# Layer 1 of a four-layer image network: the scan's gram matrices from stacked high and low parts, and its turned directions kept as rows and brought into image order by way of DRAM

## Chip, cores and metric

One Trainium2 chip, 8 cores, one launch. The batch has four images; each pair of cores takes one image, one core its upper half of outputs and the other, on turned data, its lower half, so both do all of layers 0 to 2. No core talks to another. The metric is device time in microseconds of the slowest core.

## The reference

```python
# x: [4, 96, 32, 32], four layers:
x = x + L0(_gn(x))      # 3x3 pooling, then a masked quadratic form over channel pairs
x = x + L1(_gn(x))      # the layer that is changed
# layers 2 and 3: attention without softmax and a quantised feed-forward, on tokens

# L1, E = 192 inner channels, 16 states, L = 32*32 positions, four directions k:
xi, z = split(in_proj(x)); xi = silu(depthwise3x3(xi))
xs = [xi by rows, the same reversed, xi by columns, the same reversed]
dlt, b, c = x_proj(xs);  dlt = softplus(dt_proj(dlt) + bias)
phi = exp(-cumsum(dlt * A));  h = phi * cumsum(dlt * b * x / (phi + 1e-12))
y_k = (h . c summed over the 16 states) + Ds_k
y = y_0 + un-reversed y_1 + turned back (y_2 + un-reversed y_3)
u = LayerNorm over channels (y) * z
# then 1x1 conv, 3x3 depthwise conv, 1x1 conv, squeeze and excitation
```

"By columns" is what the kernel calls the turned order (w outside, h inside).

## The kernel before

All cores run the same program. Each engine has one written-out list of instructions, tied to the others by counting semaphores; nothing is scheduled by a tool, so program order and waits are the whole order. Layer 0 fills the first third of the time with a matmul per pair tile (line 570) while SyncE (SP) loads the pair weights and factors; SP's last load is setup data, and after it SP only waits for the final store (`store`, line 430).

**Layer 1.** `layer1_in` makes the input projection, the depthwise convolution and xi. Matmuls at 652 and 653 project xi to `T_b` (16 b rows and 7 rows for dlt per direction) and to c rows, in `pa` and `pb`. In `T_b` and `T_c` partitions 0 to 63 hold the two directions by rows, 64 to 127 the two turned ones; VectorE (DVE) writes the turned half of `T_b` at 1442 and the two halves of c at 1455 (loop step i == 2) and 1457 (i == 6). c goes to two buffers `T_c[0]`, `T_c[1]`, each with the other half zero (GpSimd, POOL, clears them at 1823). ScalarE (ACT) makes two masked copies of `T_b`, `T_bp`, at 1069 (steps i = 4 and 9).

A loop of 16 steps (8 chunks of 128 positions by rows, then 8 turned chunks; PE 676 and 681, ACT 1073 and 1078, DVE 1448 and 1418) makes dlt (`DLT`) and V = dlt * x (`VT`, positions on partitions, two directions a chunk). Then PE line 713 and copies at 1087 and 1472 sum the states over chunks (`HS`), with the gate z (693, 1100) between them.

A flag worked out on the device says whether all decays are negligible. If so (the case timed here), each engine runs `flat_scan`, else `full_scan`, both inside an If with an Else.

**`flat_scan`, 8 steps.** For chunk c PE makes the grams (`gram`, line 728): two matmuls, one per direction b, of 128 columns of `T_bp[b]` with 256 columns of `T_cc` (both buffers of c side by side), so that one bank of `pc` holds direction b by rows and turned. DVE masks them to triangles (`GM`, 1482) and, between, does the small set-up of later layers (`prepare`). PE then makes the turned directions with channels on partitions, in `px`: 752 and 753, three matmuls for channels 0 to 127 and three for 128 to 191, 128 columns each. ACT evicts two chunks at a time and turns them in its write to image order (`y34`, 1107 and 1108). Last, 759 to 761 make the directions by rows with positions on partitions, 192 columns, in `pa` or `pb` (`y_row`). The grams of chunk c+1 are ahead of the products of chunk c. After the loop PE waits for ACT and adds `y34` to all eight `y_row` by matmul with the identity (767, 768), which turns channels back to positions.

**Behind it.** `all_rows` (DVE 1503 to 1527) takes the statistics of the LayerNorm per chunk as `y_tr` counts up, two chunks at a time; ACT (1138 to 1146) and DVE normalise; PE leaves the If (line 939), issues six idle matmuls (944), transposes the normalised rows (`from_rows`, 811 and 812), issues three idle ones (823), and waits for `lm_u` (DVE 1592) to begin the 1x1 convolution (819).

In these lines a float32 matmul leaves two weight loads and two matmul records; one of float32r (line 550) and a transpose leave one each. [1, L] stands for a row of L = 1024 floats, 4 KB.

## Time and profile before

| | us |
|---|---|
| median of 3 runs | 270.7 (269.29 to 270.93) |
| the profiled execution, its own time | 270.39 |
| its span, first to last instruction, slowest core | 268.6 |
| spans of the 8 cores | 267.3 to 268.6 |
| PE busy in the span | 247.4 (92%) |
| DVE / ACT / POOL busy | 175.0 / 84.9 / 47.6 |

The span leaves out 1.8 us that lie around it. All times of rows are us from the span's start, of core 6, except where a row says otherwise. Granted clocks of the cores' TensorE are 0.975 to 0.987 of full speed on average.

### The profile page before, as it was taken

The numbers are of one execution on the slowest core, as the hardware profiler recorded it, in microseconds if no ns is written. First come the engines' busy times: TensorE is split into PE (matmuls) and PEld (weight loads), VectorE is DVE, ScalarE is ACT, GpSimd is POOL, SyncE is SP. The second block draws the span as 40 slices with busy tenths as digits, with TensorE's granted clock in tenths as the row PEclk, the third lists the DMA queues.
The fourth block names the chain that finished last, engine by engine and source line by source line (L and its number), as shares of the span: only waits on it lengthen the run. The fifth ranks groups of instructions, "written<-read, shape, count | busy, mean of one in ns | idle before, by whom it ended". The sixth has DMA issues, their size and how long they took to land.

```text
span 268.6 us, 2835 instructions; the slowest of 8 cores (267.3 to 268.6 us)
## 1 busy us (share of the span) xinstructions
PE 247.4 (92%) x994; PEld 133.1 (50%) x1000; DVE 175.0 (65%) x380; ACT 84.9 (32%) x186; POOL 47.6 (18%) x36
## 2 busy tenths in 40 slices
PE   6779999999999999998999999979999999788782
PEld 2344444444433434455645898866444358336530
DVE  4959957676663559759743434156899747778654
ACT  4333000000003059648735111133674522172112
POOL 5045085780000207500000000000028000000000
PEclk9999999999999999999999999999999999979979
DMA  6986999968680000000000000000000000000001
GB/s 162 263 222 196 249 295 335 309 202 252 174 239 4 0 1 0 0 0 2 0 1 0 2 0 2 2 6 2 0 0 4 0 0 0 0 2 0 1 0 29
DMA packets 5187, 19.88 MB, mean 74 GB/s; under 512 B 848, under 2 KB 1200, under 8 KB 4784
## 3 DMA queue, kind: packets, MB, share of 16 engines
q1 hardware_dynamic: 4944, 19.40, 25.2%
q10 hardware_dynamic: 224, 0.25, 0.3%
q8 instruction: 9, 0.15, 0.2%
q14 instruction: 10, 0.08, 0.1%
HBM read 17.88 MB, written 0.98 MB: 70 GB/s over the span
## 4 chain that ended last, share of the span: by engine, by line
PE 79%; DVE 10%; ACT 3%; DMA 2%; issue 2%; SPq 0%; DVEq 0%; ACTq 0%
PE px L570 23%; PE px L618 9%; PE px L681 4%; PE px L752 3%; PE pc L728 3%; PE pb L713 2%; PE pa L841 2%; PE pc L676 2%; DMA stack<-p_low 2%; PE px L753 1%; PE pa L693 1%; PE pa L516 1%; PE pa L550 1%; PE pb L516 1%; PE px L693 1%
## 5 line engine op out<-in xcount | busy, mean ns | idle before, releaser
L570 PE MATMUL px<-ring,wsym 128*96 128x512 f32 x144 | 64.4, 592 | 0.0
L570 PEld LDWEIGHTS px<-ring,wsym 128*96 128x96 f32 x144 | 23.4, 163 | 32.1 <-issue 28.5
L1391 DVE TENSOR_TENSOR ring<-rep,ring 128x1024 f32<-128x1024 f32 x12 | 15.9, 1329 | 8.0 <-DMA ring<-pool_dram 8.0
L1029 ACT ACTIVATE arena<-pack 128x128 f32<-128x128 f32 x6 | 1.9, 388 | 58.0 <-DMA bkv<-b_kv_dram 58.0
L1411 DVE SCALAR_TENSOR_TENSOR pa<-arena,pack,pa 128x480 f32<-128x480 f32 (+2 forms) x21 | 18.5, 882 | 0.7
L1482 DVE TENSOR_TENSOR ring<-pc,pack 128x512 f32<-128x512 f32 x8 | 5.5, 691 | 14.4 <-PE pc L728 14.4
L516 PE MATMUL pc<-idle 128*128 128x512 bf16 x45 | 12.9, 424 | 1.4 <-POOL idle L1800 1.3
L618 PE MATMUL px<-arena,ring 128*128 128x512 f32 x32 | 13.9, 592 | 0.0
L1391 DVE TENSOR_TENSOR ring<-rep,pc 128x1024 f32<-128x1024 f32 x9 | 10.9, 1217 | 4.0 <-PE px L570 3.5
L1809 POOL TENSOR_TENSOR arena<-arena 128x480 f32<-128x480 f32 (+2 forms) x6 | 8.0, 1341 | 29.3 <-DMA arena<-pairs_dram 17.8
L681 PE MATMUL px<-pack,arena 128*128 128x384 f32 x32 | 13.1, 490 | 0.0
L1838 POOL MEMSET arena<- 128x204 f32 x2 | 0.6, 320 | 66.2 <-PE pb L768 66.1
L1391 DVE TENSOR_TENSOR ring<-rep,pb 128x1024 f32<-128x1024 f32 x8 | 9.5, 1210 | 3.6 <-PE pb L550 2.0
L1845 POOL TENSOR_TENSOR arena<-arena 128x1024 f32<-128x1024 f32 x3 | 7.1, 2365 | 19.9 <-ACT arena L1184 19.7
L618 PE MATMUL px<-arena 128*128 128x512 f32 x24 | 10.6, 596 | 0.0
L752 PE MATMUL px<-ring,arena 128*128 128x128 f32 (+1 forms) x64 | 10.2, 281 | 0.0
L1418 DVE TENSOR_TENSOR arena<-arena 128x384 f32<-128x384 f32 x16 | 8.6, 555 | 2.1 <-ACT arena L1078 1.9
L1814 POOL TENSOR_TENSOR wsym<-wsym,arena 128x480 f32<-128x480 f32 (+2 forms) x5 | 9.7, 1949 | 0.7
L618 PEld LDWEIGHTS px<-arena,ring 128*128 128x128 f32 x32 | 6.1, 189 | 7.7 <-issue 7.7
L1107 ACT ACTIVATE arena<-px 128x256 f32<-128x256 f32 x4 | 2.4, 612 | 23.0 <-PE px L753 23.0
L1472 DVE COPY arena<-pb 16x192 f32<-16x192 f32 x14 | 5.0, 359 | 6.9 <-PE pb L713 6.9
L1391 DVE TENSOR_TENSOR ring<-rep,pa 128x1024 f32<-128x1024 f32 x6 | 7.2, 1219 | 3.3 <-PE px L570 3.3
(312 smaller groups left out, 485.2 us busy)
## 6 DMA issues: line engine op xcount, KB each, us to landing
ring<-pool_dram SPq DMA_DIRECT2D x12, 512.0 KB, 6.9
pack<-pack_dram SPq DMA_DIRECT2D x6, 527.5 KB, 7.0
arena<-pairs_dram SPq DMA_DIRECT2D x3, 960.0 KB, 11.0
arena<-pairs_dram SPq DMA_DIRECT2D x2, 1152.0 KB, 13.2
arena<-pairs_dram SPq DMA_DIRECT2D x1, 1344.0 KB, 16.0
pool_dram<-pooled SPq DMA_DIRECT2D x6, 128.0 KB, 2.7
arena<-pairs_dram SPq DMA_DIRECT2D x1, 576.0 KB, 8.3
stack<-p_high SPq DMA_DIRECT2D x3, 128.0 KB, 3.4
```

The costliest lines, as they stand in the source:

```text
L516: mm(bank, idle[:, 0:128], idle[:, :], start=True, stop=True)
L570: return mm(px[0:C, h * HL:(h + 1) * HL], wsym[0:n, t * C:(t + 1) * C], slot(t, n)[:, h * HL:(h + 1) * HL], start=(t == 0), stop=(t == NPA ...
L618: last = mm(img(px[:, :])[:, 16 * h:16 * h + 16, :], diag[:, n * 128:(n + 1) * 128], pad[:, dy + 16 * h:dy + 16 * h + 16, dx:dx + HW], sta ...
L681: mm(q, chunk(T_b, i % NCH), W["w_dt"][:, 2 * E * turn:2 * E * (turn + 1)], start=True, stop=True) \
L728: last = mm(pc[:, o:o + 2 * CH], chunk(T_bp[b], c), T_cc[:, :, c * CH:(c + 1) * CH], start=True, stop=True)
L752: mm(dst, VT[:, NCH + c, b, e], g[:, b, 1, :], start=(b == 0), stop=False)
L1391: v.tensor_tensor(slot(n), row(rep, block), second, mul).then_inc(ev["pair_pp"], 1)
L1411: own(v.scalar_tensor_tensor(out, src, weight(t), out, mul, add))
L1418: v.tensor_tensor(VT[:, i, :, :], DLT[:, i % 4, :, :], both, mul).then_inc(ev["d_v"], 1)
L1809: g.tensor_tensor(part[2], part[2], part[3], ALU.mult).then_inc(ev["pair_wt"], 1)
L1814: g.tensor_tensor(w_pair, w_pair, part[2], ALU.add).then_inc(ev["wsym_late"], 1)
L1845: g.tensor_tensor(c2_acc[2], c2_acc[2], c2_prod[t % 2], ALU.add).then_inc(ev["tap_add"], 1)
```

## The change

`T_c` becomes one buffer with no zero halves; the masked copies `T_bp` go. ACT writes the rounded (float32r) high part of `T_b` and, once `T_c` is whole, of `T_c`; POOL writes the low parts, whole minus high. SP sends the parts to DRAM and reads them back as stacks: for each direction 64 partitions, (b high, b low) twice against (c high, c high) and (c low, c low). A gram is then one matmul of 64 rows in float32r, 128 columns, whose sum over rows is the product of the full numbers. PE waits for all eight reads before it enters the scan.

`flat_scan` has 16 steps, turned chunks first. Each makes two grams and three float32 matmuls of 192 columns with positions on partitions. Turned chunks go through `px`; ACT evicts two at once to `y_wh`, without turning; SP writes each chunk to DRAM in image order and reads all back as `y_hw` in two transfers, and PE adds them to the chunks by rows with eight identity matmuls, the first four between steps 13 to 15. The six idle matmuls ahead of `from_rows` go; the three behind become six. Chains of semaphores that orders need no more are merged, and buffers move; those lines are left out here.

```diff
-T_cc = ring[:, 0:2 * L].rearrange("p (t l) -> p t l", t=2)
-T_c = [ring[:, 0:L], ring[:, L:2 * L]]
-T_bp = [ring[:, 2 * L:3 * L], ring[:, 3 * L:4 * L]]
+T_c = ring[:, L:2 * L]
+B_split = [rows(5), rows(17.5)]
+C_split = [rows(23), ring[:, 0:L]]
+B_stack = [B_stacks[:, b * L:(b + 1) * L] for b in range(2)]
+C_stack = [C_stacks[:, b * L:(b + 1) * L] for b in range(2)]
...
-GM = ring[:, 5 * L:7 * L].rearrange("p (i d t l) -> p i d t l", i=4, d=2, t=2)
+GM = ring[:, 5 * L:7 * L].rearrange("p (i d l) -> p i d l", i=8, d=2)
 DLT = rows(18.5, 1.5).rearrange("p (i d e) -> p i d e", i=4, d=2)
-y34 = [rows(20), rows(21, 1, EB)]
-y1_all = rows(21)
+y_wh, y_hw = (rows(i, 1.5).rearrange("p (c e) -> p c e", c=NCH) for i in (20, 21.5))
...
+    def split_out(i, ready, count):
+        sp.wait_ge(ev[ready], count)
+        if i < 2:
+            sp.dma_start(split_dram[0, :, i, :], B_split[i]).then_inc(ev["out_rows"], 16)
+        else:
+            twice = C_split[i - 2].rearrange("p (v l) -> p v l", v=1).broadcast_to([128, 2, L])
+            sp.dma_start(split_dram[i - 1], twice).then_inc(ev["out_rows"], 16)
+    def stacks_in(first):
+        def source(first, d):
+            return bass.AP(tensor=split_dram.tensor, offset=(128 * first + Q * d) * 2 * L, ap=[[256 * L * first, 2], [L, 2 * N], [1, L]])
+        sp.wait_ge(ev["out_rows"], 32 * (first + 1))
+        for t in range(2):
+            for b in range(2):
+                dst = (B_stack, C_stack)[first][b]
+                sp.dma_start(dst[64 * t:64 * t + 64, :].bitcast(F32), source(first, 2 * t + b)).then_inc(ev["bc_in"], 16)
+    def turned_rows():
+        for c in range(NCH):
+            sp.wait_ge(ev["w_o"], c // 2 + 1)
+            sp.dma_start(turn_dram[:, 4 * c:4 * c + 4, :].rearrange("h w e -> w h e"), y_wh[:, c, :]).then_inc(ev["out_rows"], 16)
+        sp.wait_ge(ev["out_rows"], 16 * (4 + NCH))
+        by_row = turn_dram.rearrange("(c a) w e -> (a w) c e", c=NCH)
+        for h in range(2):
+            sp.dma_start(y_hw[:, 4 * h:4 * h + 4, :], by_row[:, 4 * h:4 * h + 4, :]).then_inc(ev["y_in"], 16)
...
+    for first in range(2):
+        split_out(2 * first, "bc_hi", first + 1)
+        split_out(2 * first + 1, "bc_lo", first + 1)
+        stacks_in(first)
+    turned_rows()
...
-                pe.wait_ge(ev["x_wh"], 4)
+                pe.wait_ge(ev["x_wh"], 2)
...
-        def gram(c):
-            if c >= 2:
-                pe.wait_ge(ev["w_gm"], c - 1)
+        def gram(j):
+            if j >= 2:
+                pe.wait_ge(ev["w_gm"], j - 1)
+            t, c = 1 - j // NCH, j % NCH
+            g = slice(64 * t, 64 * t + 64)
             for b in range(2):
-                o = c % 2 * HL + b * 2 * CH
-                last = mm(pc[:, o:o + 2 * CH], chunk(T_bp[b], c), T_cc[:, :, c * CH:(c + 1) * CH], start=True, stop=True)
+                o = j % 2 * HL + b * CH
+                last = mm(pc[:, o:o + CH], chunk(B_stack[b], c)[g, :], chunk(C_stack[b], c)[g, :], start=True, stop=True)
             last.then_inc(ev["w_g"], 1)
-        pe.wait_ge(ev["tb_nat"], 4)
+        def chunk_rows(j, y):
+            if j + 1 < TURNS:
+                gram(j + 1)
+            pe.wait_ge(ev["w_gm"], j + 1)
+            t, c = 1 - j // NCH, j % NCH
+            g = slice(64 * t, 64 * t + 64)
+            mm(y, GM[:, j % 8, 0, :], VT[:, t * NCH + c, 0, :], start=(c % 2 == 0), stop=False, skip_group_check=True)
+            mm(y, chunk(T_c, c)[g, :], HS[g, c, :], start=False, stop=False, skip_group_check=True)
+            mm(y, GM[:, j % 8, 1, :], VT[:, t * NCH + c, 1, :], start=False, stop=t == 1, skip_group_check=True).then_inc(ev["w_r"], 1)
+        def add_turned(c):
+            last = mm(y_row(c), KC["k_id"][:, :], y_hw[:, c, :], start=False, stop=True, skip_group_check=True)
+            if c % 2:
+                last.then_inc(ev["y_tr"], 1)
...
         for c in range(NCH):
-            if c + 1 < NCH:
-                gram(c + 1)
-            pe.wait_ge(ev["w_gm"], c + 1)
-            g = GM[:, c % 4]
             if c >= 4:
-                pe.wait_ge(ev["w_o"], c // 2 - 1)
+                if c % 2 == 0:
+                    pe.wait_ge(ev["w_o"], c // 2 - 1)
             elif c in (0, 2):
                 pe.wait_ge(ev["z_sb"], (1, 3)[c // 2])
-            o = c // 2 % 2 * HL + c % 2 * CH
-            for dst, e in ((px[:, o:o + CH], slice(0, 128)), (px[0:EB, o + 256:o + 256 + CH], slice(128, E))):
-                for b in range(2):
-                    mm(dst, VT[:, NCH + c, b, e], g[:, b, 1, :], start=(b == 0), stop=False)
-                last = mm(dst, HS[:, c, e], chunk(T_c[1], c), start=False, stop=True)
-            last.then_inc(ev["w_y"], 1)
-            if c in (0, 2):
-                pe.wait_ge(ev["z_sb"], (2, 4)[c // 2])
-            y = y_row(c)
-            mm(y, g[:, 0, 0, :], VT[:, c, 0, :], start=(c % 2 == 0), stop=False, skip_group_check=True)
-            mm(y, chunk(T_c[0], c), HS[:, c, :], start=False, stop=False, skip_group_check=True)
-            mm(y, g[:, 1, 0, :], VT[:, c, 1, :], start=False, stop=True, skip_group_check=True).then_inc(ev["w_r"], 1)
-        pe.wait_ge(ev["w_o"], NCH // 2)
+            o = c // 2 % 2 * HL + c % 2 * E
+            chunk_rows(c, px[:, o:o + E])
+        pe.wait_ge(ev["z_sb"], 4)
         for c in range(NCH):
-            y = y_row(c)
-            mm(y[:, 0:128], chunk(y34[0], c), KC["k_id"][:, :], start=False, stop=True, skip_group_check=True)
-            last = mm(y[:, 128:E], chunk(y1_all, c), KC["k_id"][:, 0:EB], start=False, stop=True, skip_group_check=True)
-            if c % 2:
-                last.then_inc(ev["y_tr"], 1)
+            chunk_rows(NCH + c, y_row(c))
+            if c == 5:
+                pe.wait_ge(ev["y_in"], 32)
+            if c in (5, 6):
+                add_turned(2 * c - 10)
+                add_turned(2 * c - 9)
+        for c in range(4, NCH):
+            add_turned(c)
...
-        keep_warm(3, pa[:, HL:L])
+        keep_warm(6, pa[:, HL:L])
...
         pe.wait_ge(ev["flag"], 2)
+        pe.wait_ge(ev["bc_in"], 128)
         flat = pe.value_load(flag_i[0:1, 0:1], min_val=0, max_val=1)
...
         pe.wait_ge(ev["z_sb"], 4)
-        keep_warm(6, px[:, HL:L])
         from_rows(range(0, 2), 0)
...
-            if i in (4, 9):
+            if i in (3, 9):
                 act.wait_ge(ev["tb_nat"], 2)
                 act.wait_ge(ev["tb_wh"], 1)
-                b = i // 8
-                fn(T_bp[b], T_b, ACT.Copy, scale=KC["k_mark"][:, 2 + b:3 + b]).then_inc(ev["tb_nat"], 1)
+                if i == 9:
+                    act.wait_ge(ev["tc_sb"], 2)
+                fn((B_split, C_split)[i // 8][0].bitcast(F32R), (T_b, T_c)[i // 8], ACT.Copy).then_inc(ev["bc_hi"], 1)
...
         for c in range(1, NCH, 2):
-            act.wait_ge(ev["w_y"], c + 1)
-            o, w0 = c // 2 % 2 * HL, (c - 1) * 4
-            fn(wh(y34[0])[:, w0:w0 + 8, :], px[:, o:o + 2 * CH].rearrange("p (w h) -> p w h", h=HW), ACT.Copy)
-            fn(wh(y34[1])[:, w0:w0 + 8, :], px[0:EB, o + 256:o + 256 + 2 * CH].rearrange("p (w h) -> p w h", h=HW), ACT.Copy) \
-                .then_inc(ev["w_o"], 1)
+            act.wait_ge(ev["w_r"], c + 1)
+            o = c // 2 % 2 * HL
+            fn(y_wh[:, c - 1:c + 1, :], px[:, o:o + 2 * E].rearrange("p (c e) -> p c e", c=2), ACT.Copy).then_inc(ev["w_o"], 1)
...
                 dve.wait_ge(ev["proj"], 4)
-                dve.wait_ge(ev["x_wh"], 2)
-                v.tensor_scalar(T_c[0][0:64, :], pb[0:64, :], KC["k_mark"][0:64, 1:2], None, add).then_inc(ev["tc_sb"], 1)
+                v.tensor_scalar(T_c[0:64, :], pb[0:64, :], KC["k_mark"][0:64, 1:2], None, add).then_inc(ev["tc_sb"], 1)
             if i == 6:
-                v.tensor_scalar(T_c[1][64:128, :].rearrange("p (w h) -> p h w", h=HW), img(pb[64:128, :]), KC["k_mark"][64:128, 1:2],
+                v.tensor_scalar(T_c[64:128, :].rearrange("p (w h) -> p h w", h=HW), img(pb[64:128, :]), KC["k_mark"][64:128, 1:2],
                                 None, add).then_inc(ev["tc_sb"], 1)
...
-        for c in range(NCH):
-            dve.wait_ge(ev["w_g"], c + 1)
-            if c >= 4:
-                dve.wait_ge(ev["w_r"], c - 3)
-            o = c % 2 * HL
-            v.tensor_tensor(GM[:, c % 4], pc[:, o:o + HL].rearrange("p (d t l) -> p d t l", d=2, t=2),
-                            KC["k_tri"][:, :].rearrange("p (d t l) -> p d t l", d=2, t=1).broadcast_to([128, 2, 2, CH]),
-                            mul).then_inc(ev["w_gm"], 1)
-            if c:
-                for _ in range(4):
+        for j in range(TURNS):
+            dve.wait_ge(ev["w_g"], j + 1)
+            if j >= 8:
+                dve.wait_ge(ev["w_r"], j - 7)
+            o = j % 2 * HL
+            v.tensor_tensor(GM[:, j % 8, :, :], pc[:, o:o + 2 * CH].rearrange("p (d l) -> p d l", d=2),
+                            KC["k_tri"][:, :].rearrange("p (d l) -> p d l", d=2), mul).then_inc(ev["w_gm"], 1)
+            if j:
+                for _ in range(2):
                     next(steps, None)
...
-    for t in T_c:
-        g.memset(t, 0.0).then_inc(ev["x_wh"], 1)
...
+    for i, (whole, (high, low)) in enumerate(((T_b, B_split), (T_c, C_split))):
+        pool.wait_ge(ev["bc_hi"], i + 1)
+        g.tensor_tensor(low.bitcast(F32R), whole, high, ALU.subtract).then_inc(ev["bc_lo"], 1)
...
+    turn = nc.dram_tensor("turn_dram", (HW, HW, E), F32, kind="Internal").ap()
+    parts = nc.dram_tensor("split_dram", (3, 128, 2, L), F32, kind="Internal").ap()
```

## Rows read from the trace of the kernel before

**Rows 1.** The profile's page, first line and busy time of the engines.

```profile
span 268.6 us, 2835 instructions; the slowest of 8 cores (267.3 to 268.6 us)
PE 247.4 (92%) x994; PEld 133.1 (50%) x1000; DVE 175.0 (65%) x380; ACT 84.9 (32%) x186; POOL 47.6 (18%) x36
```

**Rows 2.** Timeline, PE: start, duration of the group, line, operands, count of records.

```profile
147.29 1.99 PE L728 MATMUL pc<-ring 128*128 128x256 f32 x8
...
151.94 1.03 PE L728 MATMUL pc<-ring 128*128 128x256 f32 x4
152.81 0.61 PE L752 MATMUL px<-ring,arena 128*128 128x128 f32 x4
...
154.37 0.59 PE L759 MATMUL pa<-arena,ring 128*128 128x192 f32 x2
154.80 0.49 PE L760 MATMUL pa<-arena,ring 128*128 128x192 f32 x2
155.12 0.49 PE L761 MATMUL pa<-arena,ring 128*128 128x192 f32 x2
...
175.73 0.49 PE L767 MATMUL pa<-pack,arena 128*128 128x128 f32 x2
...
179.18 0.33 PE L768 MATMUL pb<-pack,arena 128*128 128x64 f32 x2
...
182.49 0.27 PE L811 MATMUL pc<-pack,arena 128*128 128x128 f32 x1
182.60 0.27 PE L812 MATMUL px<-pack,arena 128*64 128x128 f32 x1
```

**Rows 3.** Chain that ended last, 175 to 185 us: start, duration, what.

```profile
177.56 0.18 PE pa L768 x2
...
181.41 1.24 PE px L516 x5
...
184.71 0.48 PE pa L819
```

**Rows 4.** Timeline, PE of core 3: the first work behind its If.

```profile
178.03 0.33 PE L768 MATMUL pb<-pack,arena 128*128 128x64 f32 x2
180.26 1.47 PE L516 MATMUL px<-idle 128*128 128x512 bf16 x6 [1.89 <-issue]
```

**Rows 5.** Timelines, ACT and DVE, in the loop that makes V and in the scan.

```profile
117.27 0.49 ACT L1078 ACTIVATE arena<-px 128x384 f32<-128x384 f32 x1 [0.26 <-PE px L681]
...
120.67 1.14 ACT L1069 ACTIVATE ring<-arena,pack 128x1024 f32<-128x1024 f32 x1
...
125.99 1.14 ACT L1069 ACTIVATE ring<-arena,pack 128x1024 f32<-128x1024 f32 x1
...
123.72 1.99 DVE L1457 TENSOR_SCALAR ring<-pb,pack 64x1024 f32<-64x1024 f32 x1
...
148.46 0.69 DVE L1482 TENSOR_TENSOR ring<-pc,pack 128x512 f32<-128x512 f32 x1 [1.47 <-PE pc L728]
```

**Rows 6.** Timeline, POOL: an operation on two whole buffers of 1024 columns.

```profile
199.93 2.36 POOL L1845 TENSOR_TENSOR arena<-arena 128x1024 f32<-128x1024 f32 x1 [19.66 <-ACT arena L1184]
```

**Rows 7.** DMA: the page's queue line and issues (KB each, us to landing), and an issue on SP.

```profile
q1 hardware_dynamic: 4944, 19.40, 25.2%
...
ring<-pool_dram SPq DMA_DIRECT2D x12, 512.0 KB, 6.9
...
pool_dram<-pooled SPq DMA_DIRECT2D x6, 128.0 KB, 2.7
...
14.22 0.61 SPq L449 DMA_DIRECT2D stack<-p_high  x1
```

**Rows 8.** Stretches: busy us by engine, granted clock, DMA share of 16 engines, GB/s.

```profile
43.50:44.00 0.50, 0.50 (x3) 0.23 (x2) 0.50 (x1) 0.00 (x0) 0.49 (x1) 1.00 1.06 438
...
236.00:240.00 4.00, 3.65 (x13) 1.50 (x13) 2.13 (x7) 3.08 (x7) 0.00 (x0) 0.69 0.01 4
240.00:244.00 4.00, 3.94 (x18) 1.79 (x17) 3.74 (x12) 2.35 (x5) 0.00 (x0) 0.89 0.00 0
```

More of the change, by code:

```diff
@@ L260, in four_layers @@
         x0 = sb("x0", [C, L])
+        with ExitStack() as under:
+            C_stacks = under.enter_context(nc.sbuf_tensor("C_stacks", [128, 2 * L], F32R))
+            under.enter_context(nc.sbuf_tensor("rep_and_T_c", [128, 5 * L], F32))
+            B_stacks = under.enter_context(nc.sbuf_tensor("B_stacks", [128, 2 * L], F32R))
         rep = sb("rep", [128, 4 * L])
@@ L980, in token_scale @@
                 act.wait_ge(ev["a_ve"], 2 * k + "ab".index(g) + 1)
-                own_c(fn(ln_rs, ln_var, ACT.Ln))
+                own(fn(ln_rs, ln_var, ACT.Ln))
                 fn(ln_rs, ln_rs, ACT.Exp, scale=-0.5).then_inc(ev[g + "_rs"], 1)
@@ L1254, in layer1 @@
                     full_scan()
-                first_rows(own_a)
+                first_rows(own)
                 layer1_out()
@@ L1316, in token_statistics @@
                 n = 4 * len(which)
-                own_c(last)
+                own(last)
                 for c in range(n):
                     last = v.bn_aggr(out=mv[:, c, :], in_=st[:, 6 * c:6 * c + 6])
-                own_c(last)
+                own(last)
                 v.tensor_scalar(ln_var, mv[:, :, 1], LN_EPS, None, add).then_inc(ev[done], 1)
@@ L1697, in feed_forward @@
                     dve.wait_ge(ev["dn16"], k * 2 + h + 1)
-                    own_c(v.tensor_scalar(y16[:, cs], y16[:, cs], dcol(D_B2Q + i - 2, C), None, add))
+                    own(v.tensor_scalar(y16[:, cs], y16[:, cs], dcol(D_B2Q + i - 2, C), None, add))
                     v.tensor_tensor(xb[:, cs], xb[:, cs], y16[:, cs], add).then_inc(ev["fo"], 1)
```

31 lines of the change are left out of this document (15 added, 16 removed).

## Prediction, on record before the changed kernel ran

> **What bounds the kernel now.** I read the page's head first, then PE's timeline from 147 to 185 us, the chain of waits there, and what the other engines and the DMA queue do beside it. PE is busy 92% of the span of 268.6 us [rows 1], so what a stage costs is what PE does in it, unless a wait comes in. The scan is PE alone: it begins at 147.29, a step takes 3.5 us (grams 151.94 to 152.81, six products of 128 columns to 154.37, three of 192 columns, 0.43 for the first and 0.32 for a next one, so 1.08 in all), and the adds begin at 175.73 [rows 2]. DVE's product of a step takes 0.69 us [rows 5] and hides. Behind the scan the end is set by a chain: the fourth chunk is complete at 177.74, the idle matmuls run at 181.41, the transposes at 182.49, and the convolution starts at 184.71 [rows 2, 3]. In these 5.2 us from PE's last add (179.51) two parts are PE's own: on core 3 the idle matmuls start 1.89 us after the last add with nothing that they waited for, which I read as leaving the If, and they take 1.2 us ahead of the transposes [rows 3, 4]. The DMA queue has nothing to do in this stage.
>
> **The change part by part, if every transfer came in time.**
>
> Removed from PE: 28.4 us of loop and 3.8 us of adds (16 of them), 32.2 us from 147.29 to 179.5.
>
> Added: sixteen steps. Three products of 192 columns are 1.08 [rows 2]. Two grams of 128 columns, in one pass: the nearest row is the transpose, also one record of 128 columns with a weight load of its own, at 0.11 from start to start (182.49 to 182.60) [rows 2]. Below, 128 columns at 2.4 GHz are 0.05; above, a float32 product of 128 columns is 1.56 / 6 = 0.26. I take 0.11: one pass is what float32r is for, and weights must be loaded. A step is 0.22 + 1.08 = 1.30, sixteen are 20.8. The ends are -1.9 and +4.8 us for all 32 grams. Eight adds of 192 columns at 0.325 are 2.6. The first product waits for the first gram, its mask and the way back, 1.0 as now. Sum 24.4 instead of 32.2: 7.8 us less.
>
> DVE: sixteen products of 256 columns. 0.69 us is for 512 [rows 5]; half the columns make 0.35 to 0.69, I take 0.42. With two small steps of 0.2 that is 0.8 in a step of 1.3: hidden. With no cover it would be PE's wait, up to 0.1 to 0.3 us in the steps that convert weights. ACT's four evictions of 384 columns cost about 0.5 each [rows 5] and have 2.6 us each: hidden.
>
> The way of the turned chunks: first product at 148.3, the eighth chunk complete at 148.3 + 7 x 1.30 + 1.08 = 158.5, evicted at 159.1. SP issues the last two of eight writes, 0.6 us each [rows 7]. A write of 128 KB lands after 2.7 us [rows 7]; these have 96 KB but in pieces of 768 bytes, I allow 3.5: 163.3. The two reads have 384 KB each; a 512 KB load takes 6.9 us with the queue full [rows 7], I take 4 with an empty one, and 0.6 for the second issue: 167.9. PE reaches this wait after six chunks by rows, at 158.5 + 6 x 1.30 = 166.3. So 1.6 us of wait; between 0 and 5, by 2.7 and 6.9 us as the ends of both legs. Behind the waiting instruction stand the last two chunks and all adds, 5.3 us, and for these wait DVE's statistics.
>
> Behind the scan: the idle matmuls ahead of the transposes go (-1.2), the If's end stays (1.9). But DVE now makes its last mask just after PE's wait (about 1.6 us later), then leaves the If as well, and so starts the statistics some 3.5 us after the wait; the chain from the fourth chunk to the convolution is 184.71 - 177.74 = 7.0, less 0.6 as two chunks are then already complete. PE would be ready 9.3 us after the wait, the chain 9.9: convolution at 167.9 + 9.9 = 177.8, against 184.7. The six idle matmuls behind the transposes lie beside that chain and cost 0 (0.6 if it is faster than I think). This is -6.9 us.
>
> Ahead of the scan: ACT's two copies of 1.14 us [rows 5] become two of the same length, one moved from step 4 to 3: 0. POOL's clears go, off the path: 0. POOL's two subtractions of 2.36 us [rows 6] run beside the loop that makes V; if they held up DVE over their whole length it would be +1 to +2, if not 0. I take 0.
>
> **The way of the stacks,** on which all hangs. PE waits for all eight reads before the scan, and everything later is queued behind that wait. The high part of b is ready at about 120.9 (ACT, step 3), the low part at 123.3; SP's write of it lands 4 us later, 127.3. Then four reads of 256 KB. The high part of c waits for DVE's write of c, done at 125.71, and is ready at 127.13, where the second copy ends now [rows 5]; its low part at 129.5. Two writes of 1 MB, four more reads of 256 KB, 1.05 million bytes in each four.
>
> How long a read takes depends on how many of the 16 DMA engines share it. In the half microsecond from 43.5 all 16 moved 438 GB/s at a share of 1.06, so one moves 438 / (1.06 x 16) = 25.8 GB/s; over the whole run, in competition, 19.40 MB / (0.252 x 268.6 us x 16) = 17.9 GB/s [rows 1, 7, 8]. By all 16, four reads take 2.5 us of issues (four at 0.6) and some 3 us: b is in at 133, the writes of c land at 134.5, and c is in at about 141. That is 6 us ahead of 147.3, hidden. Each transfer of the kernel before has an outermost count of 32, 96 or 128 on both sides, so all could be dealt out 16 ways by whole outer rows. These reads are the first whose source has the outermost count 2 (the pair of repeats, then 32 rows, then 1024 floats). If the transfer is cut along the outermost dimension, only two engines work, and if each transfer takes the first two, all eight reads go through the same two. No row shows such a shape. Of the two ends I take this one, since an even cut of whole outer rows is all that the shapes so far need.
>
> The Trainium skill says the same of it (DMA: Bandwidth & Descriptors, section "Why a DMA increments its semaphore by 16 and not by 1"): the number of engines is the largest, at most 16, that divides the slowest dimension above 1 of both sides, and on the hardware queues it is the lowest-numbered ones; here 2. No run here shows it yet.
>
> The price: each of two engines has 524,288 bytes per four reads, 20.3 us at 25.8 GB/s; 2.4 us per hand-over (2.7 for a write less its own 0.3 of data). Reads of b: 127.3 + 2.4 + 20.3 = 150.0. The two writes of c, 131,072 bytes an engine, were queued behind them on these two: 5.1, so 155.1. Reads of c: 2.4 + 20.3, 177.8; with the last signals 178.5. PE would have gone on at 147.3: a wait of 31.2. After so long a pause I add one low spell of the clock; the one from 236 to 244 lost (1 - 0.69) x 4 + (1 - 0.89) x 4 = 1.7 us [rows 8].
>
> The same page (section "Specifications") gives about 27 GiB/s for one engine; by that figure the three legs would be 5 us shorter.
>
> **Sum,** against the profiled execution's own 270.4 us (0.3 below the median of the runs, 270.7): 270.4 - 6.9 + 31.2 + 1.7 = 296.4. At 17.9 GB/s the legs cost 65.9 instead of 45.7 us, 316.6; if the writes of c don't queue, 291.
>
> **The rivals.**
>
> A, the other side, faster: the reads of the stacks are hidden. One mechanism decides: the spread of a read over DMA engines. With 16, or with two that differ from one transfer to the next (131,072 bytes in 5.1 us, side by side), c is in before 147.3. For it: nearly 18 us from the last low part (129.5) to the scan (147.3), and an empty DMA queue. Against it: the outermost count of 2. Time: 270.4 - 6.9 = 263.5; from 260 with the lower ends of grams and wait to 268.5 with four-pass grams. It turns slower from where the stacks are in later than 147.3 + 6.9 = 154.2.
>
> B, the stacks are hidden but the turned rows aren't: a write of 768-byte pieces with an outermost count of 4 and a full read take twice what I allow, 7 and 8 us. The wait grows from 1.6 to 9.1 us, with a low spell of the clock behind it (1.7): 263.5 + 7.5 + 1.7 = 272.7, no change. For it: 768-byte pieces in both legs. Against it: only 0.75 MB each way in an empty queue.
>
> C, the change doesn't do what it says: float32r grams of 128 columns take four passes. Then A is 268.5 and the forecast 301. Rows give no case of so few columns; a smaller one, inside the ranges.
>
> **How the numbers follow.** Forecast (two engines) 0.62, its own range 288 to 306. A 0.31, B 0.05, a stack wait of a few us in between 0.02. Faster by over 1% are nearly all of A: 0.31. Within 1%, which is about what a measurement of this kernel can tell from no change: 0.05. Slower by over 1%: 0.64. The range must reach A to hold 8 in 10: from 261 (leaves out 0.05 of A's side) to 304 (leaves out about 0.1 of the forecast's).
>
> **What would show it.** Right: PE idle from 147 to about 178, released by a read of the stacks; stack reads that land 20 us after issue, DMA share near 2/16 = 0.12 with some 50 GB/s; steps of 1.3 us in the scan; a wait of 1 to 2 us at step 13; convolution 30.5 us after the scan's start. Wrong: reads that land in under 8 us (then A, all terms of the scan unchanged); a gram of 0.26 us (C); a second long wait at step 13 (B); a scan that is ready later than 147.3 for POOL's sake.

## The result, and the profile after

The changed kernel takes 328.4 us (median of 4 runs, 328.0 to 329.6), the kernel before in the same job 270.5: ratio 1.216, 95% interval 1.211 to 1.221. Slower, as forecast, but by 58 us where 26 were forecast, and outside the range. All eight cores are alike (spans 323.0 to 326.7 us). In some executions, whatever the kernel, the cores of one die have a lower clock and are some per cent later; ratios leave these out.

The page after, first line, busy times, the granted clock in 40 slices and the chain by engine (before: [rows 1]):

```profile
span 326.7 us, 2740 instructions; the slowest of 8 cores (323.0 to 326.7 us)
...
PE 276.7 (85%) x933; PEld 142.4 (44%) x933; DVE 179.6 (55%) x388; ACT 82.7 (25%) x182; POOL 50.5 (15%) x36
...
PEclk9999999999999999997555555555589999995996
...
PE 66%; DMA 13%; DVE 8%; SPq 4%; ACT 2%; issue 1%; POOL 1%; DVEq 0%; ACTq 0%
```

PE has 29 us more of busy time though it has 61 instructions fewer, and the clock is at half (1.2 GHz) for eleven slices of 8.2 us. DMA is 13% of the chain. PE's timeline (core 4, as are all rows of after) shows both parts; it answers to [rows 2]:

```profile
147.56 0.43 PE L734 MATMUL px<-arena,pack 96*64 96x128 f32 x2
178.74 1.10 PE L771 MATMUL pc<-C_stacks,B_stacks 64*128 64x128 f32 x4 [30.75 <-issue]
...
182.74 0.69 PE L771 MATMUL pc<-C_stacks,B_stacks 64*128 64x128 f32 x2
183.36 1.01 PE L781 MATMUL px<-arena,ring 128*128 128x192 f32 x2
184.29 1.01 PE L782 MATMUL px<-arena,ring 64*128 64x192 f32 x2
185.23 1.01 PE L783 MATMUL px<-arena,ring 128*128 128x192 f32 x2
186.17 0.69 PE L771 MATMUL pc<-C_stacks,B_stacks 64*128 64x128 f32 x2
```

The grams begin at 178.74 after 30.75 us of nothing. Then a step takes 3.43 us (182.74 to 186.17) where 1.30 was forecast. The two grams are one pass (x2 for two), so rival C is out. "Issue" is the wait on a semaphore that the view couldn't name; SP's timeline and the chain of waits (start, duration, what) name it:

```profile
154.10 5.16 SPq L499 DMA_DIRECT2D C_stacks<-split_dram  x4
```

```profile
135.72 18.37 DMA split_dram<-ring
155.76 21.83 DMA C_stacks<-split_dram
177.59 1.15 issue
```

The write of c's low part was issued at 135.72 and landed at 154.09, and the reads of c took till 177.6. Stretches (length, PE busy, granted clock, DMA share, GB/s; before: [rows 8]):

```profile
147.00:170.00 23.00, 0.99 (x8) 0.57 0.12 45
...
184.00:226.00 42.00, 42.00 (x100) 0.50 0.13 39
...
238.40:241.00 2.60, 2.14 (x15) 0.86 0.00 0
```

In the pause 0.12 of 16 engines work, that is two. In the scan PE is busy in 42.00 of 42.00 us and the clock stays at 0.50; it rises behind the scan only. The convolution (line 864) starts at 241.25, 62.5 us after the scan's start, where 30.5 was forecast. This difference, 32.0 us, is all of the miss (328.4 - 296.4). So the experiments ask why the scan stays at 1.2 GHz, and what the pause has to do with it.

### The profile page after: what moved, and what is told of

It reads as the page before. It is cut to its first block, busy times and chain, and to the rows that moved or that the text cites. A ratio compares the mean times of both kernels' runs of the same rounds, so it can differ in the third digit from the quotient of the medians.

```text
span 326.7 us, 2740 instructions; the slowest of 8 cores (323.0 to 326.7 us)
## 1 busy us (share of the span) xinstructions
PE 276.7 (85%) x933; PEld 142.4 (44%) x933; DVE 179.6 (55%) x388; ACT 82.7 (25%) x182; POOL 50.5 (15%) x36
## 4 chain that ended last, share of the span: by engine, by line
PE 66%; DMA 13%; DVE 8%; SPq 4%; ACT 2%; issue 1%; POOL 1%; DVEq 0%; ACTq 0%
PE px L611 19%; PE px L659 7%; DMA C_stacks<-split_dram 7%; DMA split_dram<-ring 6%; PE pc L771 3%; PE px L781 2%; PE px L783 2%; PE px L782 2%; SPq L488 2%; SPq L499 2%; PE pa L886 2%; PE pa L783 1%; PE pb L783 1%; PE pa L781 1%; PE pb L782 1%
## 5 line engine op out<-in xcount | busy, mean ns | idle before, releaser
L1524 DVE TENSOR_TENSOR ring<-pc,pack 128x256 f32<-128x256 f32 x16 | 6.8, 425 | 71.6 <-PE pc L771 66.4
L771 PE MATMUL pc<-C_stacks,B_stacks 64*128 64x128 f32 x32 | 10.7, 440 | 30.7 <-issue 30.7
L771 PEld LDWEIGHTS pc<-C_stacks,B_stacks 64*128 64x128 f32 x32 | 7.9, 311 | 37.1 <-issue 37.1
L557 PE MATMUL pc<-idle 128*128 128x512 bf16 x46 | 15.3, 478 | 1.3 <-POOL idle L1841 1.3
L1151 ACT ACTIVATE arena<-px 128x384 f32<-128x384 f32 x4 | 2.0, 490 | 56.3 <-PE px L783 56.3
L1461 DVE TENSOR_TENSOR arena<-arena 128x384 f32<-128x384 f32 x16 | 12.4, 797 | 1.0 <-ACT arena L1122 1.0
L1869 POOL TENSOR_TENSOR arena<-arena 128x1024 f32<-128x1024 f32 x2 | 4.7, 2363 | 42.5 <-ACT arena L1090 42.4
L717 PE MATMUL pc<-pack,arena 128*128 128x128 f32 x48 | 8.1, 276 | 2.8 <-DVE arena L1491 2.8
L717 PEld LDWEIGHTS pc<-pack,arena 128*128 128x128 f32 x48 | 5.9, 140 | 9.2 <-DVE arena L1491 5.2
L1888 POOL TENSOR_TENSOR arena<-arena 128x1024 f32<-128x1024 f32 x3 | 7.1, 2362 | 17.6 <-ACT arena L1228 17.3
```

The source lines that it names most:

```text
L557: mm(bank, idle[:, 0:128], idle[:, :], start=True, stop=True)
L717: last = pe.transpose(p[:, o:o + 128], x, KC["k_id"][:, :])
L771: last = mm(pc[:, o:o + CH], chunk(B_stack[b], c)[g, :], chunk(C_stack[b], c)[g, :], start=True, stop=True)
L1461: v.tensor_tensor(VT[:, i, :, :], DLT[:, i % 4, :, :], both, mul).then_inc(ev["d_v"], 1)
```

## The experiments

The kernel before was timed beside each group of kernels (medians 270.3 to 270.7). The "Theory" of e1_spread joins what the prediction says of the reads to the low clock that a pause brings. e9_order_idle and e13_blocks speak of reads over four engines. The trace of e1_spread, whose reads they share in shape, has more: while c's reads run (core 4, 140 to 143 us) the DMA share is 0.96 to 1.19, which is all 16.

**Is it the shape of the reads?** Each read in two, of 32 outer rows on both sides:

```diff
-    return bass.AP(tensor=split_dram.tensor, offset=..., ap=[[256 * L * first, 2], [L, 2 * N], [1, L]])
+    return bass.AP(tensor=split_dram.tensor, offset=... + 256 * L * first * v, ap=[[L, 2 * N], [1, L]])
...
-    sp.dma_start(dst[64 * t:64 * t + 64, :].bitcast(F32), source(first, 2 * t + b)).then_inc(ev["bc_in"], 16)
+    for v in range(2):
+        o = 64 * t + 32 * v
+        sp.dma_start(dst[o:o + 32, :].bitcast(F32), source(first, 2 * t + b, v)).then_inc(ev["bc_in"], 16)
```

> Each of the eight reads of the stacks becomes two reads of 32 partitions from 32 rows of DRAM, so that the outermost count is 32 on both sides. Theory (the two-engine reads made the pause, the pause made the low clock, the scan itself is cheaper): the last read lands near 141 us, PE doesn't pause before the scan, the clock stays at 1.00, a step of the scan is 1.30 us, and the time is about 265.5 us (263.5 as predicted for this case, and 2 us for the loop that makes V, which POOL's two subtractions lengthened in the changed kernel). Rival 1 (the reads are slow for another cause: the same DRAM rows read twice, or DRAM written just before): the pause stays, over 320. Rival 2 (the changed scan keeps the clock low by itself, with or without a pause): no pause, but steps of 3.4 us, about 298.

Four runs: 273.3 and 273.9, and 293.8 and 294.3, in which one or three cores lose their clock. The pause is gone: reads of c are issued at 138.3 and the scan starts at 148.84. But even with the clock at 1.00 it isn't faster than before. PE's timeline, core 4:

```profile
151.36 0.43 PE L773 MATMUL pc<-C_stacks,B_stacks 64*128 64x128 f32 x2
151.72 0.59 PE L783 MATMUL px<-arena,ring 128*128 128x192 f32 x2
152.25 0.59 PE L784 MATMUL px<-arena,ring 64*128 64x192 f32 x2
152.76 0.59 PE L785 MATMUL px<-arena,ring 128*128 128x192 f32 x2
153.29 0.43 PE L773 MATMUL pc<-C_stacks,B_stacks 64*128 64x128 f32 x2
```

A step is 1.93 us. The products are 0.52 apart, not 0.325 as between products of 128 rows [rows 2]: the step changes four times between 64 and 128 rows, and (1.93 - 1.20) / 4 = 0.18 us each, by the step of e6_rows128 below.

**Is it the pause?** 144 idle matmuls ahead of the wait; 20 behind it:

```diff
+    keep_warm(144)
     pe.wait_ge(ev["bc_in"], 128)
```

> The changed kernel with 144 idle bf16 matmuls of 512 columns (31 us at full clock) issued before the wait for the stacks; the reads stay as they are. Theory (the clock fell because PE stood idle, and only the low clock makes the scan slow): the pause still ends near 178.7 us, the clock is 1.00 through pause and scan, a step is 1.30 us instead of 3.43, and the time is 328.4 - 16 x 2.1 = 294 to 297, which is the recorded forecast. Rival (the clock falls in the scan because of what the scan does): the clock is at 1.00 to 178.7 and at 0.50 some us later, time above 315.

```diff
     pe.wait_ge(ev["bc_in"], 128)
+    keep_warm(20)
```

> The changed kernel with 20 idle bf16 matmuls of 512 columns after the wait for the stacks, ahead of the scan. Theory (after a pause dense idle matmuls end the low spell, which the scan's short float32 products don't): 5 to 9 us for the idle matmuls, then the scan at full clock, 20.8 instead of 54.8 us: 328.4 + 7 - 33 = about 302. Rival (the low clock lasts for its own time, whatever PE does): 8.6 us on top, 337.

e2_warm_pause took 326.6 and 327.6, but seven of its cores have spans of 300.8 to 303.1 with a mean clock of 0.978 to 0.985, and one 324.8. Stretches of that one, core 7:

```profile
140.00:178.00 38.00, 38.00 (x200) 1.00 0.19 68
178.00:190.00 12.00, 11.71 (x41) 0.73 0.06 18
190.00:210.00 20.00, 20.00 (x47) 0.50 0.10 28
```

It came into the scan (180.4) at full clock, with no pause, and lost it inside, at 183.3. The pause isn't needed for that, but it makes it the rule: the other seven kept the clock, and with the pause all eight lost it. Those seven missed the expected 294 to 297, as their step is 1.93 and not 1.30. In e3_wake (311.7 and 309.7, ratio 1.149) idle matmuls of 128 rows bring the clock back on all cores, and the scan keeps it (PE's timeline, core 1; products 0.52 apart):

```profile
180.11 5.83 PE L557 MATMUL pc<-idle 128*128 128x512 bf16 x20 [30.58 <-DMA C_stacks<-split_dram]
...
186.83 0.59 PE L781 MATMUL px<-arena,ring 128*128 128x192 f32 x2 [0.29 <-DVE ring L1525]
```

**Would the old scan have come back from such a pause?** The kernel before with ten reads of outermost count 2 into unused buffers, PE waiting for them:

```diff
+    for n, dst in enumerate(free):
+        sp.dma_start(dst, bass.AP(tensor=pool_dram.tensor, offset=n * 16 * L, ap=[[0, 2], [L, 32], [1, L]])).then_inc(ev["opposite_in"], 16)
...
     pe.wait_ge(ev["flag"], 2)
+    pe.wait_ge(ev["opposite_in"], 208)
```

> The kernel before, with ten reads of the shape of the changed kernel's (outermost count 2, 64 partitions, 256 KB) into unused buffers once both masked copies are made, and PE waiting for them before its scan. Theory: each takes 5.1 us of the same two engines, so all are in about 52 us after 127, near 180; DMA share 0.12. PE pauses 32 us, and then the clock: if any scan of short float32 products stays at the low clock after a pause, the old scan of 28.4 us takes over 57 and the time is 270.5 + 32 + 30 to 50 = 332 to 352. Rival (only the changed scan, with its grams of 64 rows, fails to raise the clock): one low spell of some us, 304 to 308.

308.2 and 309.9 us (ratio 1.143, 1.137 to 1.148). The pause is 36.11 us, the share 0.13, so reads of this shape are slow in the old kernel too. And the clock comes back some 4 us into the scan, which begins at 183.47 (core 3, stretches):

```profile
184.00:188.00 4.00, 4.00 (x15) 0.60 0.02 4
188.00:192.00 4.00, 4.00 (x28) 1.00 0.00 0
```

So behind the old scan's kind of work a pause costs little more than itself (core 3's span is 38.5 us longer than before, for a pause of 36.1), near what the forecast gave it. What keeps the clock down afterwards is the content of the new scan.

**Changes of rows, or rows left idle?** First with the fast reads: C's product moved next to the grams, two changes a step instead of four; and all products on 128 rows (this sums both turns in the grams and in C's product), no change:

```diff
+    mm(y, chunk(T_c, c)[g, :], HS[g, c, :], start=(c % 2 == 0), stop=False, skip_group_check=True)
     pe.wait_ge(ev["w_gm"], j + 1)
-    mm(y, GM[:, j % 8, 0, :], VT[:, t * NCH + c, 0, :], start=(c % 2 == 0), stop=False, skip_group_check=True)
-    mm(y, chunk(T_c, c)[g, :], HS[g, c, :], start=False, stop=False, skip_group_check=True)
+    mm(y, GM[:, j % 8, 0, :], VT[:, t * NCH + c, 0, :], start=False, stop=False, skip_group_check=True)
```

> e1_spread with the product of T_c (64 rows) moved next to the grams (64 rows), ahead of the wait for the mask, so that a step changes between 64 and 128 rows twice instead of four times. Theory (each change costs about 0.16 us, since the weights of the next matmul aren't loaded beside the running one: e1's step is 1.93 us against the 1.30 of the forecast): a step of 1.60, 5.3 us less than e1's undisturbed runs, 268 us, and fewer cores that fall to the low clock. Rival (the products are slow for where their operands lie, or grams of 64 rows are slow by themselves): 1.93 as before, 273.

```diff
-    last = mm(pc[:, o:o + CH], chunk(B_stack[b], c)[g, :], chunk(C_stack[b], c)[g, :], start=True, stop=True)
+    last = mm(pc[:, o:o + CH], chunk(B_stack[b], c), chunk(C_stack[b], c), start=True, stop=True)
...
-    mm(y, chunk(T_c, c)[g, :], HS[g, c, :], start=False, stop=False, skip_group_check=True)
+    mm(y, chunk(T_c, c), HS[:, c, :], start=False, stop=False, skip_group_check=True)
```

> e1_spread with all 128 rows in every gram and in the product of T_c; each then sums both turns, so this part of layer 1 is changed, and the kernel serves for its time alone. Theory (the change of rows is the cost): no 64-row matmul is left in the scan, a step is 1.30 to 1.35 us, the scan takes 9 to 10 us less than in e1, 264 to 265 us, and no core falls to the low clock in the scan. Rival (float32r grams of 128 columns, or DVE's mask in time, set the step): above 1.6.

e5_order: 272.0 us, ratio 1.006 (1.002 to 1.010); step 1.59 as expected, but the run missed 268. PE now waits for the turned rows (1.28 us on core 1, 2.34 on core 3), and behind that wait the clock is at 0.50 for the last two steps and most of the adds (core 3):

```profile
172.56 0.92 PE L789 MATMUL pa<-arena,pack 128*128 128x192 f32 x4 [2.34 <-DMA arena<-turn_dram]
```

So it is on cores 1, 3, 6 and 7, which wait for 1.28 to 2.34 us; cores 0, 2 and 4, which wait for 0.22 to 0.98 us, keep the clock or all but keep it, and so does core 5 with 1.41. e6_rows128: 268.9, ratio 0.993 (0.990 to 0.996), where 264 to 265 were expected. Its step is 1.20 (core 6):

```profile
151.10 0.47 PE L773 MATMUL pc<-C_stacks,B_stacks 128*128 128x128 f32 x2
...
152.30 0.47 PE L773 MATMUL pc<-C_stacks,B_stacks 128*128 128x128 f32 x2
```

Its wait for the turned rows is 3.39 us (core 3) where the prediction had 1.6, also with a low spell behind it, but one of some 3 us: the products are back at 0.325 from 173.96.

The same 128 rows with the slow reads and their pause:

> The changed kernel with its slow reads and its pause, and all 128 rows in every gram and in the product of T_c (the same change of the computation as in e6). Theory (a scan of 64-row and 128-row matmuls in turn doesn't bring the clock back, one of 128 rows does, as the old scan did after the same pause): the pause ends near 178.7 us, one low spell of some 4 us, then steps of 1.3: 328.4 - 31 = 296 to 300 us, the recorded forecast. Rival (it is something else in the changed scan, such as its 128-column grams or the DMAs beside it): the clock stays at 0.50, over 315.

302.4 us, ratio 1.118 (1.114 to 1.122), over its 296 to 300 but far from the rival's 315. Stretches, core 5:

```profile
186.00:190.00 4.00, 4.00 (x26) 0.91 0.14 41
190.00:200.00 10.00, 10.00 (x70) 1.00 0.22 66
```

Same pause, and 26 us less than the change: the clock is back in 6 us. These two edits to the rows give and take the long low spell. They do two things at once, though, so two kernels take them apart. e15 keeps the 64 rows and has no change within a turn (it leaves out half of the sums over the masked grams):

```diff
-    mm(y, GM[:, j % 8, 0, :], VT[:, t * NCH + c, 0, :], start=(c % 2 == 0), ...)
+    mm(y, GM[g, j % 8, 0, :], VT[g, t * NCH + c, 0, :], start=(c % 2 == 0), ...)
-    mm(y, GM[:, j % 8, 1, :], VT[:, t * NCH + c, 1, :], start=False, ...)
+    mm(y, GM[g, j % 8, 1, :], VT[g, t * NCH + c, 1, :], start=False, ...)
```

> The changed kernel with its slow reads and its pause of 31 us, and the products with the masked grams summed over 64 rows too, so that every product of the scan uses the same 64 rows within a turn and no rows change (this leaves out half of those sums). Theory 1, the change of rows keeps the clock at 0.50: without changes it is back at 1.00 within 5 us of the scan's start, and the run takes 300 to 306 us. Theory 2, half of the array at work is too little: the clock stays at 0.50 through the scan, with a step of about 2.35 us, and the run takes 318 to 324 us.

e16 is e8 with a tiny idle product of 64 rows ahead of the grams and ahead of C's product:

```diff
+    mm(pc[:, j % 2 * HL:j % 2 * HL + 16], idle[0:64, 0:128], idle[0:64, 0:16], start=True, stop=True)
...
+    mm(y[:, 0:16], idle[0:64, 0:128], idle[0:64, 0:16], start=False, stop=False, skip_group_check=True)
```

> As e8_rows128_slow_reads (all products on 128 rows, which sums both turns; pause of 31 us; 302.4 us), with two idle bf16 products of 16 columns on 64 rows in each step, one ahead of the grams and one ahead of C's product, so that the rows change four times a step while the work of the 128 rows stays. Theory 1, the changes keep the clock down: 0.50 through the scan, steps of over 3 us, 323 to 333 us. Theory 2, they cost only their own time: the clock is back at 1.00 within 6 us, step 1.9 us, and the run takes 310 to 316 us.

e15: 312.7 us (ratio 1.157). Core 0, the timeline of PE and a stretch late in the scan:

```profile
181.24 0.77 PE L771 MATMUL pc<-C_stacks,B_stacks 64*128 64x128 f32 x2
181.82 0.94 PE L781 MATMUL px<-arena,ring 64*128 64x192 f32 x2
182.56 0.84 PE L782 MATMUL px<-arena,ring 64*128 64x192 f32 x2
183.20 0.84 PE L783 MATMUL px<-arena,ring 64*128 64x192 f32 x2
183.59 0.77 PE L771 MATMUL pc<-C_stacks,B_stacks 64*128 64x128 f32 x2
```

```profile
210.00:220.00 10.00, 10.00 (x29) 0.50 0.02 5
```

e16: 325.7 us (ratio 1.205), steps of 3.19 us. Core 0 likewise:

```profile
183.69 0.19 PE L769 MATMUL pc<-idle 64*128 64x16 bf16 x1
183.81 0.69 PE L772 MATMUL pc<-C_stacks,B_stacks 128*128 128x128 f32 x2
184.30 0.95 PE L782 MATMUL px<-arena,ring 128*128 128x192 f32 x2
185.18 0.19 PE L783 MATMUL px<-idle 64*128 64x16 bf16 x1
185.30 1.01 PE L784 MATMUL px<-arena,ring 128*128 128x192 f32 x2
186.10 0.85 PE L785 MATMUL px<-arena,ring 128*128 128x192 f32 x2
186.88 0.19 PE L769 MATMUL pc<-idle 64*128 64x16 bf16 x1
```

```profile
210.00:220.00 10.00, 10.00 (x32) 0.50 0.30 84
```

Each alone is enough. With 64 rows and no change the clock stays at 0.50 through the scan (theory 2 of e15, its time below what it gave) and rises behind the adds, which are of 128 rows; with all rows at work and the changes put in it stays low till the adds too (theory 1 of e16). Neither theory was the whole: I had taken them for rivals. In e15 a step is 2.35 us, as in e8 before its clock rises: without changes products of 192 columns are 0.64 apart at 0.50 and 0.325 at 1.00, with 64 rows as with 128. The changes cost time of their own, 0.8 of e16's 3.19.

**Work in the gaps of the scan.** Idle bf16 products of 128 columns and 128 rows behind C's product, on top of e5_order: two a step (e9), or with the subtractions on DVE and idle ones ahead of the wait two (e10) or five (e11); and five with the slow reads (e12). e7 has the subtractions on DVE alone.

```diff
-    g.tensor_tensor(low.bitcast(F32R), whole, high, ALU.subtract).then_inc(ev["bc_lo"], 1)
...
+    if i in (5, 11):
+        v.tensor_tensor((B_split, C_split)[n][1].bitcast(F32R), (T_b, T_c)[n], (B_split, C_split)[n][0], sub).then_inc(ev["bc_lo"], 1)
```

> e5_order with the two subtractions that make the low parts on DVE (steps 5 and 11 of the loop that makes V) instead of POOL. Theory (POOL's subtraction stops DVE's products of two SBUF operands for its 2.4 us; DVE itself needs about 1.2 us for it): the loop that makes V is 1 to 2 us shorter than in e5, 266 to 267 us. Rival (DVE is the loop's bound, its own subtraction costs as much as POOL's hold): same as e5.

```diff
+    for _ in range(2):
+        mm(spare, idle[:, 0:128], idle[:, 0:128], start=False, stop=False, skip_group_check=True)
     pe.wait_ge(ev["w_gm"], j + 1)
```

> As e5_order (reads over four engines, C's product next to the grams), and behind C's product in each step two idle bf16 products of 128 columns on all 128 rows, into spare columns of the same bank. Theory 1, the new scan keeps too little of the array at work between its changes of rows, so that the clock leaves its upper level: with the two idle products the granted clock is 1.00 through the scan on all cores, the step is 1.59 + 2 x 0.06 = 1.70 us, and the run takes 268 to 270 us where e5_order took 272. Theory 2, the clock of the scan hangs on the changes of rows alone, and these stay: some cores fall to 0.50 to 0.7 in the scan as before, and the run takes 272 to 275 us.

> As e7_order_dve (both subtractions on DVE), with two idle bf16 products a step, and twelve idle ones of 512 columns ahead of PE's wait for the stacks. Theory 1: no core falls in the scan; the undisturbed cores of e7_order_dve had spans of 263 to 266, so 264 to 267 us for the run, below the kernel before (270.5). Theory 2: cores fall to the lower level at the start of the scan as in e7_order_dve, and the run takes 280 to 290 us.

> The changed kernel with its reads as they are (outermost count 2, pause of 31 us), C's product next to the grams and five idle products in each step. The row changes stay. Theory 1, the clock comes back when the array has work beside the 64-row products: the clock is 1.00 within 10 us of the scan's start, step 1.9 from there, and the run takes 303 to 312 us. Theory 2, the row changes hold the clock at 0.50: steps of over 3 us to the end and 325 to 335 us.

e7 took 289.3 us, a miss: five cores have spans of 264.2 to 266.1, but three sit near 285, whose clock falls within some 2 us of the scan's start and stays at 0.50 till its end. These three, cores 4, 6 and 7, are the ones on which PE had to wait for the stacks (1.41, 1.13 and 1.19 us); the five others came to the scan without a wait. As in e5, the fall goes with a wait ahead of it; that the wait is its cause wasn't tried alone. e9: 272.5 (ratio 1.008); e10: 272.2 (1.006, 1.003 to 1.009); e11: 273.7 (1.010). Their clock is 1.00 from 150 to 170 us on all eight cores, so no core of the profiled runs is like e7's three, but one of e10's twelve runs has two that are (295.9 us). The times expected of them (268 to 270, 264 to 267, and 267 to 270 for e11) aren't there; e9's time is that of its theory 2, its clock in the scan that of theory 1. In e10 and e11 the twelve idle matmuls ahead of the wait take 2.76 us themselves and put the start of the scan back to 149.22 (e10, core 3; 147.89 in e5), so they also replaced the wait: which of the two sets of idle work kept the clock isn't shown. e12: 323.4 us, between its theories. Its clock comes back within the scan, but late (core 0, stretches):

```profile
202.00:206.00 4.00, 4.00 (x18) 0.57 0.16 50
206.00:210.00 4.00, 4.00 (x29) 1.00 0.16 46
```

Cores 1, 2, 4 and 7 are like it. On 3, 5 and 6 the clock is back at 228 only, right behind the first adds, which are of 128 rows. So work of the whole array between the changes helped on five cores, after some 26 us of scan, and on three it didn't.

**A complete scan with no change of rows.** Both directions of a turn stand in one stack of 128 rows, C's in blocks with zeros beside them, so that one product of 256 columns gives both grams; the states lie in two buffers with zeros for the other turn.

```diff
-    for b in range(2):
-        o = j % 2 * HL + b * CH
-        last = mm(pc[:, o:o + CH], chunk(B_stack[b], c)[g, :], chunk(C_stack[b], c)[g, :], start=True, stop=True)
-    last.then_inc(ev["w_g"], 1)
+    o = j % 2 * HL
+    mm(pc[:, o:o + 2 * CH], chunk(B_stack[t], c), C_blocks[:, t, c, :, :], start=True, stop=True).then_inc(ev["w_g"], 1)
...
-    mm(y, chunk(T_c, c)[g, :], HS[g, c, :], ...)
+    mm(y, chunk(T_c, c), HS[t][:, c, :], ...)
```

> The scan of the change with the same result and every product on all 128 rows: both directions of a turn stand in one stack of 128 rows, C's in blocks with zeros beside them, so that one gram of 256 columns makes both, and the states lie in two buffers with zeros for the other turn. Reads over four engines. Theory 1 (what costs is the change of rows, in time and in clock): step 1.0 to 1.2 us as in e6_rows128 (1.20), clock 1.00 through the scan on all cores, 266 to 269 us. Theory 2 (the zeroing on GpSimd and the shorter runs of C's reads, 512 bytes, take back what the scan gives): the scan starts after 152 instead of 149 and the run takes 270 to 273 us.

> As e13_blocks, with the two subtractions on DVE and idle products in front of PE's waits for the stacks (twelve) and for the turned rows (thirty short ones). Theory 1: the loop for V is 2 us shorter, no low-clock spell behind the waits, 262 to 266 us, faster than the kernel before by 1.5 to 3%. Theory 2: the turned rows' transfer and DVE's own chain set the end, so that nothing is won over e13_blocks: within 1 us of it.

e13_blocks takes 268.1 us, ratio 0.991 (0.989 to 0.993): faster than the kernel before, if by under 1%. e14, with DVE's subtractions and idle products in the waits, 268.2 (0.992), its theory 2; here too the idle matmuls put the scan's start back (149.2 on the mean of the cores, 148.4 in e13). PE's timeline of e13, core 0:

```profile
150.49 0.41 PE L773 MATMUL pc<-C_stacks,B_stacks 128*128 128x256 f32 x1
...
151.59 0.42 PE L773 MATMUL pc<-C_stacks,B_stacks 128*128 128x256 f32 x1
...
167.99 1.65 PE L788 MATMUL pa<-arena,pack 128*128 128x192 f32 x4 [4.08 <-DMA arena<-turn_dram]
```

A step is 1.10 us, 0.2 under the forecast, so PE is at the turned rows' wait by 163.9 and stands there for 4.08 us, and 168 to 172 has a clock of 0.64. What the faster scan gains goes into the wait for this transfer; no run made the transfer itself faster.

## Why the prediction was wrong, by its own steps

**Right.** The way of the stacks, on which all hung. Pause 30.75 us (forecast 31.2), its end at 178.74 (178.5); c's writes landing at 154.1 behind b's reads (155.1); a share of 0.12 at 45 GB/s (0.12, some 50). In e1_spread each read is two, with 32 outer rows for the 2, and the pause goes. The Trainium skill's rule ("DMA: Bandwidth & Descriptors", section "Why a DMA increments its semaphore by 16 and not by 1") is borne out by both: here two engines, the same two for queued transfers. The high and low parts in one pass held as well (C fell). Rival A, the reads hidden, fell as an outcome; and e1_spread shows that its price, 263.5, was wrong too: 273.3. Of this, 7.2 us are the scan and some 2 us the loop ahead of it (both below).

**The step that failed** is the last of the way of the stacks: "After so long a pause I add one low spell of the clock", 1.7 us. The spell lasted from the pause to the end of the scan. I took its price from two stretches far behind the old scan [rows 8], where PE runs matmuls of 512 columns on 96 or 128 rows, and gave it to a scan in which three of five products use 64 rows. e4 and e8 show that the step holds for full rows (back within 4 to 6 us), e15 and e16 that it fails for half of them and for changing ones. In the change the spell cost 24.8 us by the split that follows.

**The term that was mis-sized:** the step of 1.30 us, by rows of 128 [rows 2] for a list that changes rows four times. At full clock it is 1.93. The miss of 32.0 us splits by e1_spread, core 4, where the same scan has a clock of 1.00: from scan to convolution 148.84 to 186.52, 37.7 us, so 7.2 over the forecast's 30.5 at full clock, and 62.5 - 37.7 = 24.8 for the clock. The 7.2 are fourteen steps at 0.63 more, 8.8, less the wait of 1.6 us that didn't come. From that wait's place to the convolution e1_spread takes 10.2 us (176.35 to 186.52) and e6_rows128 as much (169.02 to 179.21, core 3), 9.9 in the forecast.

**Smaller ones.** POOL's subtractions, taken as 0: the timeline of DVE (and of POOL) shows products for V beside one and without:

```profile
119.32 3.13 DVE L1461 TENSOR_TENSOR arena<-arena 128x384 f32<-128x384 f32 x2
...
122.72 1.01 DVE L1461 TENSOR_TENSOR arena<-arena 128x384 f32<-128x384 f32 x2
...
119.22 2.35 POOL L1877 TENSOR_TENSOR arena<-arena 128x1024 fp32r<-128x1024 f32 x1 [7.31 <-ACT arena L1113]
```

One subtraction holds a pair of products up by 2.1 us. The last product ahead of the scan starts 2.0 us later than in the kernel before on the mean of the eight cores (148.06 against 146.02; the cores differ, from 0.4 to 4.0), which is the upper end that the prediction named. In the change this is hidden in the pause; in e1_spread it counts. With the subtractions on DVE, 1.21 us each, the same product starts at 146.82 on the mean (e7; 148.12 in e5), so 1.3 us come back. On core 3 alone nothing shows (the scan starts at 147.80 and 147.89). The wait for the turned rows never came in the change, as its scan was slow; where steps are 1.1 to 1.2 us it is 2.2 to 4.9 over the cores (e6, e13), inside its bounds of 0 to 5, and brings the low spell that the prediction had given to B alone. The chain behind the scan (DVE late out of the If) came out near its size, but wasn't tried by itself.

What stays open: what the clock goes by. The runs say which streams bring it back here, not how much work of which rows would do; and why it is lost within the scan on some cores and not on others wasn't settled: e7's three cores had waited before, core 7 of e2 had not, and of e1's slower runs there is no trace. Changes of rows alone don't take the clock down: ahead of the scan products of 96 and 128 rows take turns, and the clock is 1.00 there (e1_spread, core 4, 138 to 148 us).

## What to carry to other kernels

Before a stage gets matmuls of fewer rows, look what stands beside them: price each change of rows (0.18 us here), and if anything ahead can make PE wait, price the whole stage at 1.2 GHz, since the clock may not come back. Padding with zeros to 128 rows cost PE no time here and won both back. Don't leave a DMA an outermost count of 2: with 32 on both sides c's reads had all landed by 146, 8 us after the first was issued, where with 2 they took from 154.1 to 177.6. And see what the next wait is before counting the gain. Compare a stage's start on the same core before and after, or over all cores: they differ by 2 us here.

## What the runs showed of the hardware

- A busy PE can stay at the low level: 42.00 of 42.00 us at 0.50 in the changed kernel, and some 40 us in e15 and e16. The Trainium skill ("TensorE: Matmul & The Clock Gate", section "What's actually happening") says that the clock follows how busy PE has been, and that activity releases it. Here the busy share doesn't tell the streams apart: e8 (190 to 200), e15 and e16 (210 to 220) are all at 10.00 of 10.00 us, one at 1.00 and two at 0.50. The measurement decides.
- Weight loads hide between products of the same rows and not across a change. At 0.50 products are 0.64 apart in e15 (182.56 to 183.20) and 0.94 in the changed kernel (183.36 to 184.29, 184.29 to 185.23). The same page (section "The mechanism") lets a weight load overlap matmuls in flight only where the row groups differ; these rows show the contrary, for the loads of one list. The timelines show it at 1.00 too: in e8 the load of L783 runs beside the product before it, of the same rows (190.39 to 190.88); in e1 the load of L784 starts with its own product, after 0.23 us of nothing:

```profile
190.56 0.35 PEld L783 LDWEIGHTS px<-arena,ring 128*128 128x128 f32 x2
...
152.25 0.29 PEld L784 LDWEIGHTS px<-arena,ring 64*128 64x128 f32 x2 [0.23 <-issue]
```

- An operation of POOL on two SBUF operands holds up DVE's of two SBUF operands to its end: 3.13 instead of 1.01 us. The Trainium skill ("SBUF — State Buffer", section "SBUF: two separate sides") has it as an exclusive lock on a shared pair of ports; the trace agrees.
